# Four graph layers: nodes numbered by rank, receiver rows spread from a table in SBUF, edge results gathered into an accumulator in SBUF

## The diff under test

Nodes with incoming edges are numbered by rank, in order; the others come after. A tile's edges then have consecutive ranks, so they meet at most two blocks of a table of ranked node rows that lies in SBUF (`tab`). Each tile is spread by two one-hot matmuls from the blocks `blocks[c]` and `blocks[c] + 1`, whose numbers TensorE's sequencer reads into registers, four per quad. On the way back a tile's edge results are summed (or, for the maximum, selected) by a one-hot matmul into at most 128 consecutive columns, and ScalarE copies these into an accumulator in SBUF (`acc`) at a column read into a register; the first column, shared with the tile before, is merged by ScalarE (stage 1) or VectorE (stage 2). Stage 1's messages now have edges on the partitions; stage 2 has no scan along 512 edges but scans of 64 rows of 128 edges once a group. The seeds, their clearing, the small stages, the stored rows per edge and the gathers of last edges go. Node pass 0 is folded into the prologue. The node passes 1 to 4 scatter one row per node by 98 indirect DMAs, since their two numberings differ. Stage 1 stores its one-hot matrix (256 KB a quad) and stage 2 loads it. Stage 0 still adds to the accumulators in HBM, one indirect DMA per tile.

In order: the register loads, the prologue, stage 0, the node passes, stage 1, stage 3, stage 2 and the calls.

```diff
+def values_of_quad(nc, engine, row, j, top):
+
+
+    nc.engines[engine].nop(nofuse=True)
+    why = "ranks are counted from the segments' starts: none is negative, and there are fewer than nodes"
+    return nc.values_load_multi_w_load_instructions(row[0:1, j * QUAD:(j + 1) * QUAD], engines=[engine], min_val=0, max_val=top, skip_runtime_bounds_check_because=why)[1]
...
-            def clear(g, h, k):
-                if any_yet(k):
-                    act.wait_ge(zeroed[h], 16 * k)
-                act.dma_start(seeds[bass.ds(g * GE, GE), :].rearrange("(p t) f -> p (t f)", p=P), zero[:, :]).then_inc(zeroed[h], 16)
...
+            pool_wait(pool, hid_done, 1)
+            pool_wait(pool, newid_made, 1)
+            for b in range(NB):
+                pool.indirect_dma_start(out=t["hid"][:, :], out_offset=bass.IndirectOffsetOnAxis(ap=keep.newid[:, b:b + 1], axis=0), in_=hid[:, b, :], in_offset=None).then_inc(scattered, 16)
...
-def seed_tiles(nc, t, keep, phase):
...
-    ins = [["x"], ["x", "acc0", "acc1", "acc2", "acc3"], ["own", "upd"], ["own"], ["own"]][layer]
...
-                sp.dma_start(seeds[:, h, j * QUAD:(j + 1) * QUAD, :].rearrange("p t f -> p (t f)"), by_group(t["seeds"][0:EP, :], n)[:, j * QUAD * D:(j + 1) * QUAD * D]).then_inc(edges_in[h], 16)
...
-                    mm = pe.matmul(row_ps[j % 2][:, c * D:(c + 1) * D], spread[:, h, e * P:(e + 1) * P], seeds[:, h, e, :], start=True, stop=True)
+                    for half in range(2):
+                        rows = tab[:, bass.ds(blocks[c] + half, 1), :].rearrange("p o f -> p (o f)")
+                        mm = pe.matmul(row_ps[j % 2][:, c * D:(c + 1) * D], spread[:, h, half, e * P:(e + 1) * P], rows, start=half == 0, stop=half == 1)
...
+    ins = {1: [(t["x"], 0), (t["acc0"], 0), (t["acc1"], 0), (t["acc2"], 0), (t["acc3"], 0)], 2: [(t["ranked1"], D), (t["ranked1"], 2 * D)], 3: [(t["own2"], 0)], 4: [(t["own3"], 0)]}[layer]
+    stores = {1: [(t["a1"], 0, D)], 2: [(t["own2"], 2 * D, D)], 3: [(t["own3"], 4 * D, D)], 4: []}[layer]
+    to, col, wide, index = {1: (t["ranked1"], D, 3 * D, keep.newid), 2: (t["kv"], 0, 2 * D, keep.oldid), 3: (t["types"], 0, 4 * D, keep.oldid), 4: (out, 0, D, keep.oldid)}[layer]
...
+                    pool.indirect_dma_start(out=to[:, :], out_offset=bass.IndirectOffsetOnAxis(ap=index[:, e:e + 1], axis=0), in_=rows, in_offset=None).then_inc(to_landed[h], 16)
...
+                    if layer == 2:
+                        mm = pe.matmul(ps, acc[:, 0, e * P:(e + 1) * P], wupd[:, :], start=True, stop=True)
+                    if layer == 3:
+                        mm = pe.transpose(ps, ratio[:, h, b * P:(b + 1) * P], keep.ident[:, :])
+                    if layer == 4:
+                        mm = pe.transpose(ps, acc[:, 0, e * P:(e + 1) * P], keep.ident[:, :])
...
+def edges_sum1(nc, a, t, keep, acc, tab):
...
+                blocks = values_of_quad(nc, mybir.EngineType.PE, meta[0:1, h, 0:TILES], j, NB - 1)
+                ps = msg_ps[j % 2]
+                if any_yet(free(q)):
+                    pe.wait_ge(msg_made, free(q))
+                pe.wait_ge(g.rows_in[h][j], landed(k, QUAD))
+                pe.matmul(ps[:, :], keep.ident[:, :], g.rows[:, h, j * QUAD:(j + 1) * QUAD, :].rearrange("p t f -> p (t f)"), start=True, stop=False)
+                pe.wait_ge(spread_made, made(q))
+                for c in range(QUAD):
+                    for half in range(2):
+                        rows = tab[:, bass.ds(blocks[c] + half, 1), :].rearrange("p o f -> p (o f)")
+                        pe.matmul(ps[:, c * D:(c + 1) * D], spread[:, j % 2, half, c * P:(c + 1) * P], rows, start=False, stop=False)
+                pe.wait_ge(dist_in[j % 2], landed(2 * n + j // 2, 1))
+                for c in range(QUAD):
+                    mm = pe.matmul(ps[:, c * D:(c + 1) * D], dist[0:1, j % 2, c * P:(c + 1) * P], w_dist[:, :], start=False, stop=c == QUAD - 1)
+                mm.then_inc(pre_made, 1)
+
+            def reduce_quad(n, h, k, j):
...
+                for c in range(QUAD):
+                    mm = pe.matmul(red_ps[j % 2][:, c * P:(c + 1) * P], msg[:, j % 2, c * P:(c + 1) * P], hot[:, j % 2, c * P:(c + 1) * P], start=True, stop=True)
...
+            def collect(n, h, k, j):
+                at = values_of_quad(nc, mybir.EngineType.Activation, meta[0:1, h, TILES:2 * TILES], j, NP - 1)
+                act.wait_ge(red_made, made(QUADS * n + j))
+                for c in range(QUAD):
+                    e = j * QUAD + c
+                    to, before = at[c], TILES * n + e
+                    red = red_ps[j % 2][:, c * P:(c + 1) * P]
+                    if any_yet(before):
+                        act.wait_ge(copied, before)
+                    act.copy(acc[:, 0, bass.ds(to + 1, P - 1)], red[:, 1:P]).then_inc(copied, 1)
+                    if any_yet(before):
+                        act.wait_ge(merged, before)
+                    first = acc[:, 0, bass.ds(to, 1)]
+                    act.activation(first, red[:, 0:1], ACT.Identity, bias=first).then_inc(merged, 1)
...
+                for half in range(2):
+                    ins = v.tensor_scalar(spread[:, j % 2, half, :], rel[:, h, j * QE:(j + 1) * QE], keep.iota[:, half:half + 1], None, ALU.is_equal)
...
+                v.tensor_tensor(hot[:, j % 2, :].rearrange("p (c f) -> p c f", f=P), place_ps[:, 0:P].unsqueeze(1).broadcast_to([P, QUAD, P]), own, ALU.is_equal).then_inc(hot_made, 1)
...
-                sp.dma_start(seeds[:, h, :, :].rearrange("p t f -> p (t f)"), by_group(t["seeds"][0:EP, :], n)).then_inc(g.edges_in[h], 16)
...
-                sp.dma_start(by_group(t["sum1"], n), g.out[:, h, :, :].rearrange("p t f -> p (t f)")).then_inc(g.stored[h], 16)
...
-                pe.matmul(ps[:, :], w_dist[:, :], dist[:, h, j * QE:(j + 1) * QE], start=True, stop=False)
-                for c in range(QUAD):
-                    e = j * QUAD + c
-                    pe.matmul(ps[:, c * P:(c + 1) * P], seeds[:, h, e, :], spread[:, h, e * P:(e + 1) * P], start=False, stop=False)
-                pe.wait_ge(g.rows_in[h][j], landed(k, QUAD))
-                for c in range(QUAD):
-                    mm = pe.matmul(ps[:, c * P:(c + 1) * P], g.rows[:, h, j * QUAD + c, :], keep.ident[:, :], start=False, stop=c == QUAD - 1)
-                mm.then_inc(pre_made, 1)
...
-                    mm = pe.transpose(turn_ps[j % 2][:, c * P:(c + 1) * P], run[:, j % 2, c * P:(c + 1) * P], keep.ident[:, :])
...
-                v.tensor_tensor_scan(run[:, j % 2, :], same[:, h, j * QE:(j + 1) * QE], msg[:, j % 2, :], run[:, (j - 1) % 2, QE - 1:QE], ALU.mult, ALU.add).then_inc(run_made, 1)
...
+def edges_max3(nc, a, t, keep, acc):
...
+                for c in range(QUAD):
+                    mm = pe.matmul(red_ps[j % 2][:, c * P:(c + 1) * P], back[:, j % 2, c * P:(c + 1) * P], hot[:, j % 2, c * P:(c + 1) * P], start=True, stop=True)
...
+                    act.copy(acc[:, 0, bass.ds(at[c], P)], red_ps[j % 2][:, c * P:(c + 1) * P]).then_inc(copied, 1)
...
+def edges_attend2(nc, a, t, keep, acc, tab):
...
+                for c in range(QUAD):
+                    for half in range(2):
+                        rows = tab[:, bass.ds(blocks[c] + half, 1), :].rearrange("p o f -> p (o f)")
+                        mm = pe.matmul(q_ps[j % 2][:, c * D:(c + 1) * D], spread[:, j % 2, half, c * P:(c + 1) * P], rows, start=half == 0, stop=half == 1)
...
+                for i, rows in enumerate((val[:, j % 2, :], wide[:, :])):
+                    for c in range(QUAD):
+                        mm = pe.matmul(red_ps[j % 2][:, i * QE + c * P:i * QE + (c + 1) * P], rows[:, c * P:(c + 1) * P], hot[:, j % 2, c * P:(c + 1) * P], start=True, stop=True)
...
+                    act.activation(first[:, j % 2, c, :], red[:, :, c, 0], ACT.Copy, scale=fade[:, h, 1, e:e + 1]).then_inc(first_made, 1)
+                    if any_yet(TILES * n + e):
+                        act.wait_ge(copied, TILES * n + e)
+                    act.copy(acc[:, :, bass.ds(at[c] + 1, P - 1)], red[:, :, c, 1:P]).then_inc(copied, 1)
...
+                prod = q_ps[j % 2][:, :].rearrange("p (t f) -> p t f", f=D)
+                v.tensor_tensor(prod, prod, g.rows[:, h, j * QUAD:(j + 1) * QUAD, 0:D], ALU.mult).then_inc(prod_made, 1)
+                v.tensor_reduce(score[:, h, :, j * QUAD:(j + 1) * QUAD].rearrange("p a t -> p t a"), q_ps[j % 2][:, :].rearrange("p (t a c) -> p t a c", a=HEADS, c=HC), AX.X, ALU.add).then_inc(score_made, 1)
...
+                v.tensor_tensor_scan(top[:, :], far[:, h, :], turn_ps[0:HT, 0:P], LOW, ALU.add, ALU.max).then_inc(top_made, 1)
+                v.tensor_tensor_scan(peak[:, ::-1], far_next[:, h, ::-1], top[:, ::-1], LOW, ALU.add, ALU.max).then_inc(peak_made, 1)
...
+                v.tensor_tensor(val[:, j % 2, :].rearrange("p (t a c) -> p t a c", a=HEADS, c=HC), rows, of, ALU.mult).then_inc(val_made, 1)
...
```

(133 more changed lines are left out.)

1287 lines of the change are left out of this document (629 added, 658 removed).

## What the kernel has to compute

```python
def reference(x, src, dst, edge_type_4, edge_weight, edge_weight1, ...):
    # N = 12500 nodes, E = 200000 edges, 128 features; dst is sorted
    edge_index = jnp.stack([src, dst])
    x = _layernorm(x + _L0(x, ...))     # a layernorm after every layer
    x = _layernorm(x + _L1(x, ...))
    x = _layernorm(x + _L2(x, ...))
    x = _layernorm(x + _L3(x, ...))

# _L0: the receivers are src, the rows come from dst
    hidden = jnp.einsum('ni,oi->no', x, W) + b
    out = jax.ops.segment_sum(edge_weight[:, None] * hidden[dst], src, num_segments=N)
# _L1
    msg_repr = jnp.concatenate((x[src], x[dst], edge_dist), axis=-1)
    node_messages = jax.nn.relu(msg_repr @ W_msg + b_msg)
    aggr = jax.ops.segment_sum(node_messages, dst, num_segments=N)
    new = x @ W_res + jax.nn.relu(jnp.concatenate((x, aggr), axis=-1) @ W_upd + b_upd)
# _L2: attention, 4 heads of 32
    scores = jnp.einsum('ehc,ehc->eh', q[dst], k[src]) / np.sqrt(C)
    m = jax.ops.segment_max(scores, dst, num_segments=N)
    ex = jnp.exp(scores - m[dst])
    denom = jax.ops.segment_sum(ex, dst, num_segments=N)
    out = jax.ops.segment_sum(v[src] * (ex / denom[dst])[:, :, None], dst, num_segments=N)
    new = out.reshape(N, H * C) + x @ Wr + br
# _L3: the edge's type chooses the weight
    msg[e] = x[src[e]] @ weight[rel[e]] + bias[rel[e]]
    agg = jax.ops.segment_max(msg, dst, num_segments=N)
    h = x @ weight[-1] + bias[-1] + jnp.where((deg > 0)[:, None], agg, 0)
```

## Baseline

| | |
|---|---|
| time, median of 3 | 11057.27 us (11056.23 to 11064.65) |
| the profiled execution, span | 11055.0 us |
| prologue and node pass 0 | from 0 to the first scatter-add at 551.0 us |
| edge stage 0 | 551.0 to about 3520 us |
| node pass 1 with its small stage | to about 3770 us |
| edge stage 1 | about 3770 to 5940 us |
| node pass 2 with its small stage | to about 6310 us |
| edge stage 2 | about 6310 to 8690 us |
| node pass 3 | to about 8900 us |
| edge stage 3 | about 8900 to 10880 us |
| node pass 4 | to 11055 us |
| busy: PE, DVE, ACT, POOL | 6170.9, 5094.7, 3018.1, 8251.5 us |
| moved by DMA | 1795 MB, 162 GB/s over the span |

### Its profile

How to read it: one execution, slowest core, us unless ns; L and a number is a source line. 1 busy time by engine, 2 the same in 40 slices (tenths; PEclk the granted TensorE clock), 3 DMA queues, 4 the chain that set the end, 5 groups by cost and what they waited for, 6 DMA issues and landing times. The chain is left out here.

```text
span 11055.0 us, 118630 instructions
## 1 busy us (share of the span) xinstructions
PE 6170.9 (56%) x31096; PEld 4522.4 (41%) x31096; DVE 5094.7 (46%) x7567; ACT 3018.1 (27%) x6780; POOL 8251.5 (75%) x7012
## 2 busy tenths in 40 slices
PE   0244443333343588888886588888888643333331
PEld 0233333333332256656664255555555433333331
DVE  2133333333333422222223399999999832222223
ACT  0022222222221122222222266666666411111112
POOL 3488888888886577777776677777777567777776
PEclk5566666666666777777777799999999965555555
DMA  9855555555555755555555566666666643333334
GB/s 347 263 90 89 89 86 86 86 86 86 86 87 111 228 196 186 195 196 185 196 185 163 159 218 222 220 220 222 218 223 217 194 150 130 130 132 131 132 132 120
DMA packets 1053839, 1795.03 MB, mean 162 GB/s; under 512 B 184849, under 2 KB 738452, under 8 KB 977634
## 3 DMA queue, kind: packets, MB, share of 16 engines
q1 hardware_dynamic: 563060, 1103.70, 29.1%
q0 software_dynamic: 424960, 561.95, 23.5%
q10 hardware_dynamic: 65760, 128.72, 3.3%
HBM read 1130.75 MB, written 663.04 MB: 162 GB/s over the span
## 5 line engine op out<-in xcount | busy, mean ns | idle before, releaser
L785 POOL DMA_INDIRECT acc<-edge_sums,edge_ix x1568 | 2490.4, 1588 | 509.1 <-issue 418.8
L916 POOL DMA_INDIRECT edge_rows<-kv,edge_ix x1568 | 1862.8, 1188 | 485.2 <-issue 477.6
L916 POOL DMA_INDIRECT edge_rows<-a,edge_ix x1568 | 1676.1, 1069 | 485.1 <-issue 466.5
L916 POOL DMA_INDIRECT edge_rows<-rel,edge_ix x1568 | 1479.9, 944 | 523.3 <-issue 474.4
L819 PE MATMUL edge_sum_psum<-edge_weighted,edge_equal 128*128 128x128 f32 x3136 | 562.4, 338 | 1755.5 <-ACT edge_weighted L835 1753.5
L819 PEld LDWEIGHTS edge_sum_psum<-edge_weighted,edge_equal 128*128 128x128 f32 x3136 | 515.8, 249 | 1771.4 <-issue 1769.0
L1040 DVE TENSOR_TENSOR_SCAN edge_run<-edge_same,edge_run,edge_msg 128x512 f32<-128x512 bf16 x392 | 503.8, 1285 | 1532.4 <-ACT edge_msg L1010 1393.1
L1123 DVE TENSOR_TENSOR_SCAN edge_run<-edge_far,edge_run,edge_in_psum 128x512 f32<-128x512 bf16 x392 | 501.7, 1280 | 1463.2 <-PE edge_in_psum L1083 1463.2
L1083 PE MATMUL edge_in_psum<-keep_ident,edge_rows 128*128 128x128 f32 x1568 | 436.7, 434 | 1205.6 <-DMA edge_rows<-rel,edge_ix 1205.6
L1083 PEld LDWEIGHTS edge_in_psum<-keep_ident,edge_rows 128*128 128x128 f32 x1568 | 280.4, 217 | 1361.7 <-DMA edge_rows<-rel,edge_ix 883.0
L843 ACT COPY edge_sums<-edge_sum_psum 128x512 f32<-128x512 f32 x392 | 233.0, 594 | 2007.6 <-DMA acc<-edge_sums,edge_ix 1916.2
(11 more groups left out here) (151 smaller groups left out, 13580.9 us busy)
## 6 DMA issues: line engine op xcount, KB each, us to landing
edge_seeds<-seeds SPq DMA_DIRECT2D x196, 1024.0 KB
edge_seed<-seed SPq DMA_DIRECT2D x294, 512.0 KB
sum<-edge_out SPq DMA_DIRECT2D x98, 1056.0 KB
seeds<-pro_zero ACTq DMA_DIRECT2D x98, 1024.0 KB
edge_seeds<-seeds SPq DMA_DIRECT2D x392, 256.0 KB
sum<-edge_out SPq DMA_DIRECT2D x98, 1024.0 KB
edge_far<-far SPq DMA_DIRECT2D x196, 512.0 KB
max<-edge_out SPq DMA_DIRECT2D x98, 1024.0 KB
```

The lines of the kernel that those rows point to most:

```text
L785: pool.indirect_dma_start(out=t[f"acc{e % ACCS}"][:, :], out_offset=bass.IndirectOffsetOnAxis(ap=ix[:, h, e:e + 1], axis=0), in_=sums[:, h ...
L916: pool.indirect_dma_start(out=self.rows[:, h, e, :], out_offset=None, in_=table[:, :], in_offset=bass.IndirectOffsetOnAxis(ap=self.ix[:, h ...
```

## Timing with the edit

New time over old: 0.9667, so faster.

The changed kernel takes 10689.88 us (10686.85 to 10691.63) against 11056.75 us (11050.54 to 11064.65) before: a ratio of 0.9667, with a 95% interval of 0.9653 to 0.9681. The time lies 10 us from the forecast, but by terms that cancel. The profiled execution's span went from 11055.0 to 10689.9 us.

The account below looks back on a forecast made before the run. The prediction took GpSimd's indirect DMAs to bound stages 0, 1 and 3, and VectorE stage 2, GpSimd after the change. Sum: 11057 - 220 - 200 - 30 + 100, about 10700 us, 8 times in 10 between 10250 and 11350.

Parts of the forecast that it names:

- GpSimd's indirect DMAs set the pace of stages 0, 1 and 3: Edge stages 0, 1 and 3: bound by GpSimd's one indirect DMA per tile, 7.65 us a quad in stage 0, 5.51 in stage 1.
- these DMAs would cost what they had cost: Edge stages: the change leaves these indirect DMAs in place, so halved DMA traffic buys little; GpSimd's 5.51 us a quad in stage 1.
- stage 1 would get 100 us slower through TensorE: Stage 1: two wide and 32 short TensorE passes a quad take 5.8 us against GpSimd's 5.51, adding 100 us.
- the half microsecond a quad that was added for the register loads: Stage 1, TensorE: about 5.3 us a quad at full clock, taken as 5.8 us with register loads in its way.
- stage 2 was bound by VectorE before, with GpSimd close below: Stage 2 before the change: VectorE busy 2191 of 2200 us, GpSimd's 5.99 us a quad close below.
- GpSimd's old 5.99 us a quad: Stage 2 after the change: VectorE loses its long scans, GpSimd binds at 5.99 us a quad, about as long as before.
- the prologue would save 220 us: Prologue: without the seeds' clearing and node pass 0, 330 us for 551, saving 220.
- the node passes and small stages would save 200 us: Between the edge stages: dropping the small stages and the gathers of last edges in passes 1 to 4 saves about 200 us.
- stage 0 would stay within 50 us of what it took: Stage 0: its indirect DMAs remain, so its time stays within 50 us of before; the same was claimed for stage 3.
- the strongest rival: Stages 1 and 2: unpriced register loads and addressed copies stall three engines, 7 us a quad, ending near 11500 us; slower had 0.23.

## Afterwards

### Why the sum came out right and several of its terms did not

The main cause of the 3.3% is that the middle two edge stages became faster, and both for what VectorE no longer does. Stage 1 became 164 us shorter because VectorE holds up GpSimd's indirect DMAs less. Scans that read both operands from SBUF are 123 us of it: so much shorter was stage 1 of the kernel before when only its scan's second operand moved to PSUM. The other 41 us are put down by the trace alone to the comparison that makes the one-hot matrix: of delay, that is gather time beyond 945 ns each, 71 us lay under it then and 30 us lie there in the changed kernel, where it is 512 wide instead of 2048. Stage 2 became 241 us shorter because VectorE, which had been busy all the time, had less to do. That its scans no longer hold up the gathers was needed too: at the old 1188 ns a gather GpSimd alone would take 5.99 us a quad, as long as before (an estimate, from four gathers and 1.24 us of issue). The rest is a shorter start (-150 us) against a longer node pass 3 (+222 us); everything else sums to -32 us.

- **That GpSimd's indirect DMAs set the pace of stages 0, 1 and 3: right.** In stage 3 their mean stayed at 944 ns, and it takes 1956.2 us for 1956.4. In stage 1 the mean gather fell from 1069 to 964 ns, 165 us over 1568 gathers, and the stage by 164 us.
- **That these DMAs would cost what they had cost: wrong, and the largest mistake of mechanism.** The forecast took 5.51 us a quad as GpSimd's fixed price in stage 1. The undisturbed price is 945 ns a gather (the median before and after); the rest of the mean was time in which VectorE held GpSimd up. With only the scan's second operand moved from SBUF to PSUM, the kernel before did stage 1 in 2029 us for 2153, at more traffic (204 GB/s for 193). With a scan of two SBUF operands added to the changed kernel, stage 1 took 2118 us for 1988; with the same scan reading one operand from PSUM it took 1986 us; with 1.5 MB more loaded per group (208 GB/s for 130) 1988 us. The Trainium skill says in "SBUF — State Buffer", section "Who interferes with whom", that VectorE and GpSimd share one pair of SBUF ports, that a VectorE instruction with at most one SBUF input outside the two-port modes does not contend, and that `tensor_scalar` can enter such a mode. The runs agree for the scans (130 us with two SBUF inputs, nothing with one), and the trace agrees for the comparison, a `tensor_scalar`: 107.7 us of stage 0's delay lies under it. No run moved or removed a comparison.
- **That stage 1 would get 100 us slower through TensorE: wrong in sign.** The clock rose as forecast, from 0.77 to 0.99 of full speed, that is to the 2.4 GHz level nearly all the time, with TensorE busy 97%. The passes cost what was forecast: the groups' busy times sum to 2105 us over 392 quads, 5.4 us for the forecast 5.3, and they overlap. What did not show is the half microsecond a quad that was added for the register loads: the quads come every 5.07 us, GpSimd's pace, and GpSimd waits 2.4 us in the whole stage for TensorE.
- **That stage 2 was bound by VectorE before, with GpSimd close below: right; that it would then go at GpSimd's old 5.99 us a quad: wrong.** With one operand of the kernel before's scans (the factors by which a running sum is scaled down) in PSUM, the gathers fell from 1188 to 966 ns and GpSimd waited 409 us for its next indices, yet the stage did not get shorter (2381 us for 2340), with VectorE busy 1991.6 of 2000 us. So VectorE's work was the bound, and the 5.99 us were themselves GpSimd held up by VectorE. After the change a quad takes 5.35 us: 4 x 980 ns of gathers, 1.15 us of issue, and 0.29 us of waiting for VectorE to release a buffer.
- **That the prologue would save 220 us: too much, 150.** Its last scatter starts at 347 us, close to the forecast 330; the 54 us from there to the first scatter-add, for the barrier, the table's load and the pipeline's first quads, were not priced.
- **That the node passes and small stages would save 200 us: wrong in sign, they cost 153 us more.** The forecast counted what goes and put nothing down for what the passes now do instead. Passes 1, 2 and 4 saved 69 us together, pass 3 takes 222 more. Its VectorE queue now adds a step's biases before it normalises the next step, so the step's matmuls have nothing to hide behind: 8.3 us of waiting a step, 14 steps. With the old order put back the time fell to 10584 us, and the stretch from 480 to 376 us. The reciprocal, now taken for every feature column, costs 5.75 us a step instead of 0.33, 76 us in the pass. The other 42 us or so lie at the stretch's two ends in the trace: stage 2's pipeline runs on for 49 us after its last gather starts (27 before), and stage 3's first gather starts 35 us after the pass's last bias addition (12 before), of which VectorE takes 10.6 us to clear the accumulator. No run tested these or the reciprocal.
- **That stage 0 would stay within 50 us of what it took: right.** It takes 37 us more: the mean scatter-add rose from 1588 to 1613 ns, 39 us in all, with two wide comparisons a group for one. That the comparisons are the reason rests on overlap alone.
- **That register loads and addressed copies might stall three engines, at 7 us a quad in stages 1 and 2 and 11500 us in all, the strongest rival: it did not come.** Quads take 5.07 and 5.35 us. Its own terms, 585 and 390 us on a sum without the 100 us for stage 1, make about 11580 us.

So the sum was right by luck: a loss that did not come in stage 1 and gains that nobody forecast in stages 1 and 2 made up for the node passes, the dearer start and stage 0: against the forecast, -264, -211, +353, +70 and +37 us, together -15.

### What to carry to other kernels

A stage that is paced by GpSimd's indirect DMAs has a price per DMA that can be read as the median and the mean of their durations: where the two differ (1069 and 945 ns in stage 1 before), look at what VectorE runs as the long ones start, before assuming that the traffic or the descriptors set the price. Here a VectorE scan cost such a stage nothing when one of its operands lay in PSUM (1986 us for 1988). When a pass is pipelined by hand, the order of an engine's stages within a step is a term of its own: what waits for the step's own result should come last, which was worth 104 us in node pass 3.

### What the runs showed of the hardware that was not expected

Two VectorE instructions of equal length, a scan of 128 x 512 at 1214 and 1209 ns, differ by 131 us over 392 uses in what they cost GpSimd's gathers, by the place of one operand.

Element-wise operations that read both operands from SBUF hold up a gather too, if it starts under one. In stage 2 before the change no gather starts in the first 0.6 us of the addition of the mask that separates the segments, and hardly any of the gather time beyond 945 ns lies under it (0.4 of 381 us). With one operand of that kernel's scans moved to PSUM the gathers start at other moments. There 94 of them start 0.2 to 0.3 us into that addition, and they last a median of 0.30 us longer than 945 ns. One of them, between the addition and the scan that follows it:

```profile
6273.98 0.68 DVE L1328 TENSOR_TENSOR edge_fall<-edge_fall,edge_far 128x512 f32<-128x512 f32 x1
6274.24 1.25 POOL L916 DMA_INDIRECT edge_rows<-kv,edge_ix  x1 [4.46 <-ACT edge_ix L929]
6274.58 1.27 DVE L1345 TENSOR_TENSOR_SCAN edge_den<-edge_fade_psum,edge_den,edge_ex 128x512 f32<-128x512 f32 x1
```

The scan with one operand in PSUM is hardly the reason: those of stage 3 lengthen no gather, whenever it starts. In stage 0 before, the scatter-adds that start 0.1 to 0.2 us into an element-wise product of two SBUF tiles (0.69 us long) last a median of 0.45 us longer than 1543 ns, those that start 0.4 to 0.5 us into it 0.13 us: what is held up waits for about the rest of the operation. This is read from the traces; no run changed such an operation.

Register loads and register-addressed matmuls, four and eight a quad, left TensorE busy 97% of stage 1.
